# Further expert jobs of 96 and 32 columns with two lists of units, and the first past projection ahead of the cross attention's branch

**Profiler page.** The page is one execution under the profiler, slowest core; times in us unless marked ns, Lnnn a source line. Parts: engine busy times, 40 slices in busy tenths (PEclk is TensorE's granted clock), DMA queues, the critical chain, the costliest instruction groups (busy, mean ns, idle before and its releaser), DMA issues. The chain is left out here.

```text
span 1422.2 us, 39424 instructions
## 1 busy us (share of the span) xinstructions
PE 1317.2 (93%) x15646; PEld 691.6 (49%) x15646; DVE 1051.3 (74%) x516; ACT 1027.5 (72%) x1468; POOL 23.3 (2%) x21
## 2 busy tenths in 40 slices
PE   4999999999999799999999999989999899799997
PEld 3555555555555455555555555545464554444443
DVE  4999999999999899999999999822524565421111
ACT  3999999999999799999999999601210773222222
POOL 2000000000000000000000000000200000000000
PEclk8999999999999999999999999999999999899999
DMA  7444444444444354444444444140100300999995
GB/s 258 143 150 140 151 151 140 151 151 140 151 150 142 113 153 150 140 152 151 140 151 151 140 151 150 51 172 30 32 0 0 120 2 2 336 344 397 400 395 215
DMA packets 104389, 222.50 MB, mean 156 GB/s; under 512 B 9726, under 2 KB 10238, under 8 KB 104332
## 3 DMA queue, kind: packets, MB, share of 16 engines
q1 hardware_dynamic: 104332, 221.71, 47.0%
HBM read 221.15 MB, written 0.52 MB: 156 GB/s over the span
## 5 line engine op out<-in xcount | busy, mean ns | idle before, releaser
L488 DVE TENSOR_TENSOR rk<-rk,probs 128x4096 f32<-128x4096 f32 x194 | 858.4, 4425 | 19.3 <-ACT probs L358 12.2
L358 ACT ACTIVATE probs<-sc_three,bias 128x1536 f32<-128x1536 f32 x392 | 607.6, 1550 | 0.0
L557 PE MATMUL sc_one<-qt,kt 32*128 32x256 f32 x1568 | 444.4, 402 | 51.7 <-ACT probs L356 45.7
L557 PE MATMUL sc_three<-qt,kt 32*128 32x256 f32 x4704 | 449.9, 402 | 0.0
L586 PE MATMUL acc<-probs,nat 128*32 128x256 f32 x6272 | 421.4, 386 | 6.1 <-DVE raw L505 6.1
L557 PEld LDWEIGHTS sc_one<-qt,kt 32*128 32x128 f32 x1568 | 261.6, 185 | 236.1 <-ACT probs L356 211.1
L356 ACT ACTIVATE probs<-sc_one,bias 128x512 f32<-128x512 f32 x392 | 272.2, 694 | 16.0 <-PE sc_three L557 10.9
L557 PEld LDWEIGHTS sc_three<-qt,kt 32*128 32x128 f32 x4704 | 277.3, 185 | 0.0
L586 PEld LDWEIGHTS acc<-probs,nat 128*32 128x32 f32 x6272 | 164.0, 109 | 205.0 <-issue 131.3
L866 ACT ACTIVATE rk<-b_bank,brk_c 128x512 f32<-128x512 f32 x16 | 11.0, 686 | 114.7 <-PE b_bank L1106 114.7
L367 ACT ACTIVATE x_junk<-msk 128x256 f32<-128x256 int32 x198 | 84.3, 426 | 0.0
(11 more groups left out here) (259 smaller groups left out, 898.3 us busy)
## 6 DMA issues: line engine op xcount, KB each, us to landing
kt<-in_ctx_k SPq DMA_DIRECT2D x196, 256.0 KB, 2.7
nat<-in_ctx_v SPq DMA_DIRECT2D x196, 256.0 KB, 3.1
w<-in_w SPq DMA_DIRECT2D x16, 2048.0 KB, 18.8
msk<-in_mask_c SPq DMA_DIRECT2D x66, 384.0 KB, 3.1
rk<-in_w SPq DMA_DIRECT2D x10, 2048.0 KB, 18.8
wr<-in_w SPq DMA_DIRECT2D x5, 2048.0 KB, 15.8
past<-in_w SPq DMA_DIRECT2D x5, 2048.0 KB, 18.9
past<-in_past_t SPq DMA_DIRECT2D x1, 2048.0 KB, 16.9
```

Source lines behind the costliest of these rows:

```text
L358: act.activation(probs[:, u % SLOTS, 1:HG], three[:, u % 2], ACT.Exp, bias=bias[:, 1, at]).then_inc(S["exp"], 1)
L488: dve.tensor_tensor(into, into, probs[:, u % SLOTS:u % SLOTS + 2], ALU.add).then_inc(S["den"], 1)
L557: return pe.matmul(out, keys[rows], qt[rows, of], start=True, stop=True, tile_position=(HD * j, 0))
```

**Timings so far.**

| what | before |
| --- | --- |
| time, median of 3 runs | 1421.17 us (1420.61 to 1421.64) |
| the profiled execution's own time | 1424.09 us |
| its span in the profile | 1422.2 us |
| TensorE (PE) busy | 1317.2 us, 93% |
| VectorE (DVE) busy | 1051.3 us, 74% |
| ScalarE (ACT) busy | 1027.5 us, 72% |
| HBM read, over the span | 221.15 MB, 156 GB/s |
| evictions of the first product's second half, by ScalarE: one for each job | 9 |

**Computes.**

```python
x = x + xattn(ctx, ctx, layernorm(x), mask, Wv, Wk, Wq, Wo, bo)      # 16 heads, 25088 keys

def attn(hidden, past, ...):
    output = ...                                   # attention of the 256 tokens to themselves
    rq = split_heads(output @ Wrq + brq)
    rk = split_heads(past @ Wrk + brk)             # past: 2 states x 1024 rows
    rv = split_heads(past @ Wrv + brv)
    ...

def ffn(h, gate_w, w1, b1, w2, b2):                # E = 14 experts, D = 512, F = 1024
    probs = softmax(h @ gate_w.T)
    top2_p, top2_i = top_k(probs, 2)
    w = top2_p / maximum(top2_p.sum(-1), 1e-10)
    hh = gelu(einsum('nd,edf->nef', h, w1) + b1)
    all_out = einsum('nef,efd->ned', hh, w2) + b2
    out0, out1 = all_out[n, top2_i[:, 0]], all_out[n, top2_i[:, 1]]
    return clip(h + w[:, 0:1] * out0 + w[:, 1:2] * out1, -100, 100)
```

**Change tried.** A further job holds one wide unit of 96 columns and one slim unit of 32, from two lists. An expert with up to 32 tokens beyond its 64 takes a slim unit, with 33 or more a wide one, and what is beyond 96 more is split in the same way. The tokens are counted twice in one column (rows 0 and up for wide, 32 and up for slim). The products of a further job are issued in three column groups, 64, 32 and 32. The counts are copied in the first pair, their rank and the list are made in the second pair, and the second product of the first pair waits only for the copy of the counts. The PSUM becomes one tensor for both attentions, and the first of the 32 past projections (four matmuls) is issued in the cross attention, ahead of the read of the flag. The core of the diff:

```diff
+            bank = Buffers(nc, both).ps("bank", [P, 8, D])
+            with ExitStack() as mem:
+                cross_attention(nc, Buffers(nc, mem), sem, a, bank, ident, ones, xres, wr, past, rk, past_ready, past_done)
...
             pe.matmul(ok_ps, sums[:, 3:4], ones[:, 0:1], start=True, stop=True).then_inc(S["oksum"], 1)
+
+            def first_past():
+
+                for c in range(CT):
+                    last = pe.matmul(one.rearrange("p g q -> p (g q)"), wr[:, c, 0:P], past[:, c, 0:D],
+                                     start=c == 0, stop=c == CT - 1)
+                return last
+
+            pe.wait_ge(past_ready, 48)
+            pe.wait_ge(S["okrow"], QT + 11)
+            first_past().then_inc(past_done, 1)
             pe.wait_ge(S["flag"], 1)
             general = pe.value_load(flag[0:1, 0:1], min_val=0, max_val=1)
...
+                if n:
+                    for c in range(CT):
+                        if n % 2:
+                            lhs, rhs = past[:, c, k * P:(k + 1) * P], wrv[:, c]
+                        else:
+                            lhs, rhs = (wrk[:, c, (k % CT) * P:(k % CT + 1) * P],
+                                        past[:, c, (k // CT) * D:(k // CT + 1) * D])
+                        last = pe.matmul(slots[:, n % 2], lhs, rhs, start=c == 0, stop=c == CT - 1)
+                    last.then_inc(past_done, 1)
...
-    BLOCKS = SQ // HALF - 1
-    UNITS = 2 * SQ // (HALF + 1) + 1
-    MORE = UNITS // 2
-    VE = BLOCKS * NE
+    WIDE, SLIM = 96, 32
+    MORE = 2 * SQ // (HALF + 1)
+    BLOCKS = 2
+    SLIM_AT = 32
+    VE = 2 * SLIM_AT
...
     def expert_of(eng, n, x):
-        at = 2 * n + x
+        at = 2 * x * MORE + n
         return eng.value_load(extra[0:1, at:at + 1], min_val=0, max_val=NE - 1)
+
+    def unit_of(eng, n, x):
+        at = (2 * x + 1) * MORE + n
+        return eng.value_load(extra[0:1, at:at + 1], min_val=0, max_val=BLOCKS * NE)
 
     def half(x):
         return slice(x * HALF, (x + 1) * HALF)
+
+    shares = [slice(0, WIDE), slice(WIDE, P)]
...
-                    gelu(job, [(half(x), bass.ds(pair[x], 1)) for x in range(2)])
+                    gelu(job, [(shares[x], bass.ds(pair[x], 1)) for x in range(2)])
...
+            for kind in range(2):
+                for n in range(BLOCKS):
+                    dve.tensor_tensor(chosen[:, :, kind, n * NE:(n + 1) * NE], pick[:, :, 0], pick[:, :, 1], ALU.add)\
+                       .then_inc(S["chosen"], 1)
...
+            jobs = Chain(dve, S["over"])
+
+            def count_overflow():
+
+                jobs(dve.tensor_copy(over[:, 0:1], small[0:VE, C_COUNT:C_COUNT + 1]))
+                row = row_no[0:VE, 0:1]
+                link(dve.tensor_scalar(slim[:], row, SLIM_AT - 0.5, None, ALU.is_gt))
+                link(dve.tensor_scalar(block_no[:], row, NE - 0.5, slim[:], ALU.is_gt, ALU.subtract))
+                link(dve.scalar_tensor_tensor(block_no[:], row, SLIM_AT + NE - 0.5, block_no[:], ALU.is_gt, ALU.add))
+                link(dve.tensor_scalar(limit[:, 0:1], block_no[:], float(WIDE), HALF + SLIM + 0.5, ALU.mult, ALU.add))
+                link(dve.scalar_tensor_tensor(limit[:, 0:1], slim[:], -float(SLIM), limit[:, 0:1], ALU.mult, ALU.add))
+                link(dve.tensor_scalar(limit[:, 1:2], slim[:], -4.0 * SQ, 4.0 * SQ + SLIM, ALU.mult, ALU.add))
+                link(dve.tensor_tensor(limit[:, 1:2], limit[:, 1:2], limit[:, 0:1], ALU.add))
+                link(dve.tensor_scalar(over[:, 1:2], over[:, 0:1], limit[:, 0:1], None, ALU.is_gt))
+                jobs(dve.scalar_tensor_tensor(over[:, 1:2], over[:, 0:1], limit[:, 1:2], over[:, 1:2], ALU.is_lt, ALU.mult))
+                link(dve.tensor_scalar(says[:, 3:4], slim[:], -float(SLIM_AT), row, ALU.mult, ALU.add))
+                link(dve.scalar_tensor_tensor(says[:, 2:3], block_no[:], -float(NE), says[:, 3:4], ALU.mult, ALU.add))
+                link(dve.tensor_scalar(says[:, 3:4], says[:, 3:4], 1.0, None, ALU.add))
+                link(dve.tensor_tensor(says[:, 2:4], says[:, 2:4], slim[:].to_broadcast([VE, 2]), ALU.mult))
+                link(dve.tensor_scalar(says[:, 1:2], row, 1.0, None, ALU.add))
+                link(dve.scalar_tensor_tensor(says[:, 0:1], block_no[:], -float(NE), row, ALU.mult, ALU.add))
+                link(dve.tensor_scalar(limit[:, 0:1], slim[:], -1.0, 1.0, ALU.mult, ALU.add))
+                link(dve.tensor_tensor(says[:, 0:2], says[:, 0:2], limit[:, 0:1].to_broadcast([VE, 2]), ALU.mult))
+                link(dve.tensor_copy(ahead_of[:], before[0:VE, 0:VE]))
+                jobs(dve.memset(ahead_of[0:SLIM_AT, SLIM_AT:VE], 0.0))
                 link(dve.memset(place_v[:, :, 0:1], -1.0))
                 for n in range(BLOCKS):
                     at = slice(1 + n * NE, 1 + (n + 1) * NE)
-                    link(dve.tensor_scalar(place_v[:, :, at], place[:], -float(HALF * (n + 1)), None, ALU.add))
-                jobs(dve.tensor_scalar(over[:, 0:1], small[0:VE, C_COUNT:C_COUNT + 1], limit[:, 1:2], None, ALU.is_gt))
+                    link(dve.tensor_scalar(place_v[:, :, at], place[:], -float(HALF + WIDE * n), None, ALU.add))
+
+            def rank_overflow():
+
                 dve.wait_ge(S["counted"], 2)
-                jobs(dve.tensor_copy(over[:, 1:2], small[0:VE, C_COUNT + 1:C_COUNT + 2]))
-                jobs(dve.tensor_scalar(second[:], count_to[0:VE, 0:UNITS], over[:, 1:2], over[:, 0:1], ALU.is_equal,
+                jobs(dve.tensor_copy(over[:, 2:3], small[0:VE, C_COUNT + 1:C_COUNT + 2]))
+                jobs(dve.tensor_scalar(second[:], count_to[0:VE, 0:MORE], over[:, 2:3], over[:, 1:2], ALU.is_equal,
                                        ALU.mult))
+
+            def list_further():
+
                 dve.wait_ge(S["counted"], 3)
-                dve.tensor_copy(extra[:], small[0:1, C_LIST:C_LIST + 3 * UNITS]).then_inc(S["extra"], 1)
+                dve.tensor_copy(extra[:, 0:4 * MORE], small[0:1, C_LIST:C_LIST + 4 * MORE]).then_inc(S["extra"], 1)
+                dve.tensor_scalar(extra[:, 4 * MORE:], small[0:1, C_LIST + 4 * MORE:C_LIST + 5 * MORE], 1.0, None, ALU.min)\
+                   .then_inc(S["extra"], 1)
...
                 raw_half(i)
+                if i == 1:
+                    rank_overflow()
                 back(i + 1)
                 if i == 0:
+                    count_overflow()
+                if i == 1:
                     list_further()
+
+            dve.wait_ge(S["extra"], 2)
...
+                select(job, job % 2, [(shares[x], place_v, bass.ds(unit[x], 1)) for x in range(2)])
+                weigh(job, job % 2, [(shares[x], place_v, bass.ds(unit[x], 1), bass.ds(pair[x], 1)) for x in range(2)])
...
+            def thirds_of(job, weights):
+                wide, slim = weights[2 * (job % 2)], weights[2 * (job % 2) + 1]
+                return [(slice(0, HALF), wide), (slice(HALF, WIDE), wide), (slice(WIDE, P), slim)]
...
                 first_product(i, halves_of(i, w1))
+                if i == 1:
+                    pe.wait_ge(S["y_out"], 1)
+                    pe.wait_ge(S["over"], 3)
+                    pe.matmul(small[0:VE, C_COUNT + 1:C_COUNT + 2], ahead_of[:], over[:, 1:2], start=True, stop=True)\
+                      .then_inc(S["counted"], 1)
...
+                if i == 1:
+                    pe.wait_ge(S["over"], 5)
+                    for n in range(5):
+                        lhs = says[:, n:n + 1] if n < 4 else ones[0:VE, 0:1]
+                        last = pe.matmul(small[0:1, C_LIST + n * MORE:C_LIST + (n + 1) * MORE], lhs, second[:],
+                                         start=True, stop=True)
+                    last.then_inc(S["counted"], 1)
...
                 if i == 0:
                     pe.wait_ge(S["over"], 1)
-                    pe.matmul(small[0:VE, C_COUNT + 1:C_COUNT + 2], before[0:VE, 0:VE], over[:, 0:1], start=True,
-                              stop=True).then_inc(S["counted"], 1)
-                    pe.wait_ge(S["over"], 3)
-                    for n, lhs in enumerate((limit[:, 2:3], limit[:, 3:4], ones[0:VE, 0:1])):
-                        last = pe.matmul(small[0:1, C_LIST + n * UNITS:C_LIST + (n + 1) * UNITS], lhs, second[:],
-                                         start=True, stop=True)
-                    last.then_inc(S["counted"], 1)
-                    pe.wait_ge(S["extra"], 1)
+                if i == 1:
+                    pe.wait_ge(S["extra"], 2)
                 pe.wait_ge(w2_in[i % 2], 32 * (i // 2 + 1))
                 second_product(i, halves_of(i, w2))
...
-                    first_product(job, halves_of(job, w1))
+                    first_product(job, thirds_of(job, w1))
...
-                    second_product(job, halves_of(job, w2))
+                    second_product(job, thirds_of(job, w2))
```

More of the change, by code:

```diff
@@ L94, in build @@
         past_ready = sem("past_ready")
+        past_done = sem("past_done")
         gate_in = sem("gate_in")
@@ L97, in build @@
```

(101 more changed lines are left out.)

**Forecast.** The prediction took TensorE, busy without a gap from job to job in the expert part, as the path. Savings of 20.0 + 1.7 + 0.9 + 1.2 - 0.3 = 23.5 us gave 1397.7 us, range 1391 to 1416 us.

**Effect.** Run time stayed within half a per cent, down by 0.49%.

| what | before | after |
| --- | --- | --- |
| time, median of 5 runs each | 1420.61 us | 1412.86 us |
| ratio | | 0.9951, 95% interval 0.9938 to 0.9964 |
| span of the profiled execution | 1422.2 us | 1413.0 us |
| HBM read | 221.15 MB | 212.76 MB |
| evictions of the first product's second half by ScalarE, one for each job | 9 | 8 |

The kernel is faster by 7.8 us, where 23.5 us less were forecast. One of the two further jobs is gone, as forecast: eight jobs and 8.4 MB less read. But the job that is left got longer. The fence shows rows of the timeline of TensorE in the changed kernel: start, duration, line, output tile, shapes, count.

The account below looks back on a forecast made before the run.

Parts of the forecast that it names:

- The job removed: Expert part: one further job instead of two, saving 20.0 us from its gather to its second product's end; chance 0.7.
- three cases: Further jobs needed with 96 and 32 columns: one at 0.7, two at 0.16, three at 0.14.
- three column groups should run beside each other as two did; I add nothing: Further job's products in the expert part: three column groups run side by side, at no added time.
- The list: First pair's second product: wait 1.7 us shorter, 0.9 us from the product behind it, 0.3 us lost in second pair.
- The projection: Four matmuls moved ahead of the branch: 1.7 us less at warm rate, about 0.5 lost to later branch, 1.2 us.
- A third further job: Expert part: three experts just over 64 fill one list, adding a job, 1437.7 us; three jobs had chance 0.14.

**Why the prediction was wrong.**

- **The job removed: right.** The prediction took from the trace that two further jobs were run, said that the counts can't be seen there, and held it likeliest that 96 and 32 columns would do with one. The trace after has eight jobs for nine. That was the likeliest of three cases, given a chance of 0.7. The stretch saved was read as 20.0 us, from the gather to the end of the second product.

- **The failed step: "three column groups should run beside each other as two did; I add nothing".** This is the main cause of the outcome, a gain of 7.8 us and not of 23.5 us. The two products of the further job took 15.7 and 15.9 us, where two groups of 64 took 6.9 and 7.0 us: 17.7 us of the 20.0 us were given back. The matmuls on 64 columns and those on 32 did not run beside each other: in the first product they are busy for 8.5 and 8.4 us of 15.7 us. The rows that the prediction went by hold groups of one width only, so no row stood behind a price of nothing. With four groups of 32 columns, all of one width and with all the work kept, both products took 7.1 us and the kernel 1395.8 us; with two groups of 64 in the further job, in which the columns 64 to 96 meet the other expert's weights, it took 1395.5 us. So the mixed widths alone cost 17 us of the kernel's time.

- **What the mixed widths cost is two things.** The arithmetic: a product of the further job has 16 passes of 64 columns and 16 of two groups of 32 at 0.43 us each, 13.8 us, and 16 changes of width. With the same matmuls ordered so that the width changes 4 times, a product took 14.1 us for 15.7 us, 0.13 us for each change. The larger thing is that the passes of one width don't share their time with those of the other: 16 passes in which both ran beside each other would take 6.9 us by the same estimate, and these 32 take 13.8 us. The Trainium skill, TensorEngine Tiling (Array Packing), section Key Properties, says "Changing tiling mode (not just tile) drains the TensorE". The traces agree: 64 to 32 columns is such a change, and with 16 of them in a product the two widths are busy for 8.5 and 8.4 us of its 15.7 us.

- **The list: right in size; what ended the wait is argued.** The list of the further units was moved from the first pair to the second. The wait of the first pair's second product was forecast to end with the gelu of the first half, 1.7 us earlier, with 0.9 us more from the product behind it and 0.3 us lost in the second pair, 2.3 us net. The gap became 1.5 us shorter (1.9 for 3.4 us). The profile puts its end down to a small VectorE operation of the count (`over`, at 1249.8 us), but the code waits there only for the copy of the counts, done at 1247.9 us, and for the gelu. The first eight of the sixteen gelu instructions, which take 3.4 us from 1247.9 us, end by estimate near 1249.6 us. That fits the gelu; no run tested it. From the first product's start to the second's end the first pair took 20.7 us where it had taken 23.9 us (1236.22 to 1256.87, and 1240.74 to 1264.60), 3.2 us less; the three kernels with other groups or another order in the further job took 20.6 to 20.7 us too. The product behind the gap gave more than forecast: 7.1 us for 8.8 us, as the clock granted to it was 1.00 where it had been 0.81 behind a gap of 3.4 us, a part of it at the lower of the two levels, 1.2 GHz. The second pair took 0.7 us more from its first product to its second (12.4 for 11.7 us). Net 2.5 us.

- **The projection: right in direction, too small.** The first projection of the past states was moved ahead of the branch between the attentions. Forecast were 1.7 us for its four matmuls less 0.5 us for a later branch. But the trace has two records for each of these float32 matmuls: the eight records that the prediction read as two projections are one, worth 3.6 us at a granted clock of 1.00. Nor is the branch later: from the end of the flag's write to the first VectorE instruction behind it there are 5.1 us in both traces, and the moved projection ends within them. It was also taken that as many slow matmuls would follow behind the branch. The first eight records there took 6.7 us before (granted clock 0.53), behind 6.0 us without a matmul, 5.4 us in the changed kernel (0.68) behind 2.3 us, and 3.7 us in each of the three kernels with other groups or another order, which keep the move. So this part missed as well. With the projection put back behind the branch the kernel took 1416.2 us, so the move is worth about 3.4 us, which is known only roughly: the intervals of the two ratios to the kernel before overlap (0.9955 to 0.9979, and 0.9938 to 0.9964).

- **The sum.** 20.0 - 17.7 + 2.5 + 3.4 is 8.2 us; 7.8 us were measured. The 3.4 us in it are known only roughly. Without the step on the column groups it would have been 25.9 us, and the kernel with equal groups measured 24.7 us (1420.5 less 1395.8).

- **The chances and the other side.** A third further job, the way named to a slower kernel, didn't come. The range from 1391 to 1416 us held the time by luck, for a case that the prediction had not named: one job removed, and its gain spent on the job that stayed.

**What to carry to other kernels.**

When one matmul is split into several column groups so that they run beside each other, try first with all groups of the same width: two groups of 64 and four of 32 cost nearly the same here (6.9 and 7.1 us), 64 with 32 and 32 more than double (15.7 us). Before a gain is booked for work removed, look at what the work that stays becomes, and take its price from a row with the same shapes; where there is none, the range should say so. Count the trace's records against the matmuls of the code before a record's time is multiplied.

**What the runs showed of the hardware that was not expected.**

- Matmuls of 128x64 and 128x32 stationary columns, issued in turns, ran one width after the other: 15.7 us for 48 records, against 7.1 us for 64 records of one width of 32 and 6.9 us for 32 records of 64.
- A change of width cost about 0.13 us (15.7 us with 16 changes, 14.1 us with 4).
- The granted clock of the self attention differs between profiles also where the matmuls are the same. From 1080 to 1110 us it was 0.94 in the profile before (first row: length and busy times, then clock, DMA share and GB/s) and 1.00 with the projection put back (second row), a kernel whose self attention issues the same matmuls, about 1.5 us later. In the changed kernel it was 0.89. From the flag to the experts those first two profiles differ by 3.4 us (288.9 and 285.5 us). What sets the clock there is not shown. Differences of 2 to 3 us between two profiles say little of a change unless the stretch that it touches shows them.

```profile
1080.00:1110.00 30.00, 26.80 (x139) 12.98 (x138) 9.49 (x12) 8.31 (x9) 1.47 (x4) 0.94 0.26 93
```

```profile
1080.00:1110.00 30.00, 26.67 (x153) 12.73 (x155) 9.85 (x11) 8.48 (x10) 1.47 (x4) 1.00 0.24 88
```
